# Gated expert bias moved from TensorE products to VectorE in a fused attention and MoE kernel

**Trace summary.** One profiled execution on the slowest core, in us unless ns is written; L12 is line 12 of the kernel. 1 busy time (PEld: TensorE's weight loads), 2 busy tenths in 40 slices (PEclk: granted clock), 3 DMA queues, 4 the chain that ended last, 5 costly groups with the idle time before them and its releaser, 6 DMA issues.

```text
span 1699.3 us, 23071 instructions; the slowest of 8 cores (1695.0 to 1699.3 us)
## 1 busy us (share of the span) xinstructions
PE 1653.4 (97%) x8712; PEld 816.9 (48%) x8864; DVE 410.9 (24%) x1134; ACT 369.0 (22%) x678; POOL 94.1 (6%) x90
## 2 busy tenths in 40 slices
PE   4999999999999999998999999999999999999998
PEld 2445446556465555554444444444444444444443
DVE  4634001212122325354331102112011021120210
ACT  1333330121312121223302203113022040130220
POOL 2212000000000001111000000000000000000000
PEclk8999999999999999999999999999999999999999
DMA  9732001306134246479531110210211202102101
GB/s 199 190 99 88 25 1 47 78 1 139 36 73 101 75 101 140 102 174 225 130 114 38 63 70 18 88 62 22 91 37 63 73 15 87 62 23 89 37 13 62
DMA packets 75164, 133.91 MB, mean 79 GB/s; under 512 B 37016, under 2 KB 45336, under 8 KB 73008
## 3 DMA queue, kind: packets, MB, share of 16 engines
q1 hardware_dynamic: 59344, 109.34, 20.2%
q0 software_dynamic: 15712, 23.09, 9.2%
HBM read 113.49 MB, written 42.01 MB: 92 GB/s over the span
## 4 chain that ended last, share of the span: by engine, by line
PE 95%; DMA 3%; issue 1%; DVE 0%; POOL 0%; SPq 0%; ACT 0%; DVEq 0%; POOLq 0%; ACTq 0%
PE psC L362 26%; PE psB L382 13%; PE psA L382 13%; PE psC L290 9%; PE psA L315 4%; PE psA L314 4%; PE psB L316 4%; PE psB L290 4%; PE psC L276 4%; PE psA L237 3%; PE psB L237 3%; PE psB L276 2%; PE psC L260 2%; DMA wv_s<-wvT 2%; PE ptr L338 1%; PE ptr L224 1%
## 5 line engine op out<-in xcount | busy, mean ns | idle before, releaser
L362 PE MATMUL psC<-lt,w 128*128 128x512 bf16 x2006 | 443.2, 380 | 6.2 <-DMA lt<-ln2t_scr 4.0
L362 PEld LDWEIGHTS psC<-lt,w 128*128 128x128 bf16 x2048 | 200.2, 98 | 247.9 <-issue 9.5
L697 ACT ACTIVATE hT<-psC,b1s 128x512 bf16<-128x512 f32 x256 | 175.9, 687 | 636.1 <-PE psC L362 632.9
L382 PE MATMUL psA<-w,hT 128*128 128x512 bf16 x1002 | 222.9, 379 | 1.2
L382 PE MATMUL psB<-w,hT 128*128 128x512 bf16 x1002 | 222.6, 379 | 1.4 <-issue 0.3
L571 DVE TENSOR_TENSOR hT<-hT,gbc 128x512 bf16<-128x512 bf16 x256 | 107.3, 425 | 305.5 <-ACT hT L697 305.5
L314 PE MATMUL psA<-vK,pT 128*128 128x344 bf16 x528 | 163.1, 309 | 1.8 <-DVE pT L505 1.8
L315 PE MATMUL psA<-vK,pT 128*128 128x344 bf16 x528 | 163.2, 309 | 0.0
L316 PE MATMUL psB<-vK,pT 128*128 128x337 bf16 x528 | 162.1, 307 | 0.0
L290 PE MATMUL psC<-qb,xT 128*128 128x512 bf16 (+3 forms) x748 | 159.8, 362 | 1.1
L382 PEld LDWEIGHTS psB<-w,hT 128*128 128x128 bf16 x1024 | 98.9, 98 | 122.4 <-issue 5.9
(11 more groups left out here) (83 smaller groups left out, 1020.0 us busy)
## 6 DMA issues: line engine op xcount, KB each, us to landing
xb<-x SPq DMA_DIRECT2D x64, 512.0 KB, 4.5
x_scr<-xb SPq DMA_DIRECT2D x32, 512.0 KB, 8.0
xo<-x_scr SPq DMA_DIRECT2D x32, 512.0 KB, 3.2
out<-xo SPq DMA_DIRECT2D x32, 512.0 KB, 2.6
w<-w1s POOLq DMA_DIRECT2D x8, 1024.0 KB, 25.4
ln2t_scr<-lnT SPq DMA_DIRECT2D x32, 256.0 KB, 5.8
w<-w2s POOLq DMA_DIRECT2D x8, 1024.0 KB, 15.2
lt<-ln2t_scr SPq DMA_DIRECT2D x8, 1024.0 KB, 5.7
```

The costliest lines, as they stand in the source:

```text
L362: mm = pe.matmul(psC[:, (hk % 2) * 512:(hk % 2) * 512 + 512], w1[:, kd, hc * 128:(hc + 1) * 128], lt[:, kd, :], start=(kd == 0), stop=(kd ...
L382: pe.matmul(pv[tl % 2][:, half * 512:(half + 1) * 512], lhs, w2[:, hc, half * 512:(half + 1) * 512], start=(p == 0), stop=False)
L697: s.activation(hT[:, hc, :], psC[:, (hk % 2) * 512:(hk % 2) * 512 + 512], AF.Gelu, bias=b1s[:, hc:hc + 1]).then_inc(e_ge, 1)
```

**Starting point.**

- median of 3: 1702.82 us (1702.31 to 1726.84)
- profiled execution: its time, its span: 1700.87 us, 1699.3 us
- spans of the eight cores: 1695.0 to 1699.3 us
- granted TensorE clock, share of full speed: 0.994 to 0.998
- busy: TensorE, VectorE, ScalarE, GpSimd: 1653.4, 410.9, 369.0, 94.1 us
- chain that ended last: TensorE 95%, DMA 3%, issue 1%
- 8-row products (L392): 64, starts from 855.2 to 1694.5 us
- gating of the hidden chunks (L571) on VectorE: 256 of 425 ns
- small product of gates on VectorE (L557): 32 of 232 ns

**Reference program.**

```python
# per sequence: x is [4096, 1024]; float32 in and out
x = x + attention(layernorm(x), Wq, Wk, Wv)      # one head, causal, dk = 1024
y = layernorm(x)
logits = norm(y) @ norm(centroids).T + y @ w_route.T      # 8 experts
gates = top_2_softmax(logits)                             # [token, 8], two of them not zero
h = gelu(einsum('sd,edh->seh', y, w1) + b1)               # 8 x 512 hidden
expert_out = einsum('seh,ehd->sed', h, w2) + b2           # b2: [8, 1024]
x = x + einsum('se,sed->sd', gates, expert_out)
```

**Change tried.** The 8-row products remain only in the first FFN group; in groups two to eight the last of the 64 products closes the sum. The gates of each tile are kept on VectorE's side in SBUF (gtok, one more small operation per tile), and b2, cast to bf16 and broadcast to 128 partitions, is loaded once into the space of the four xb tiles, after their last use. For tiles 4 to 31 VectorE adds, expert by expert, b2 times the token's gate to the residual tile in eight chained operations: for tile 4 ahead of its final addition, for each later tile right after the final addition of the tile before it. One gates load and its semaphore replace two.

```diff
--- before.py
+++ after.py
@@ -123,12 +123,14 @@
         hT, _ = at("hT", [128, 32, 512], BF16, aP)
         wv, _ = at("wv_s", [128, KD, D], BF16, aP)
         wq, _ = at("wq_s", [128, KD, D], BF16, aP + 16384)
-        xb = [at("xb%d" % i, [128, D], F32)[0] for i in range(4)]
+        b2v, aX = at("b2v", [128, NEXP, D], BF16)
+        xb = [at("xb%d" % i, [128, D], F32, aX + 4096 * i)[0] for i in range(4)]
         ln = [at("ln%d" % i, [128, D], BF16)[0] for i in range(2)]
         lnT = [at("lnT%d" % i, [128, D], BF16)[0] for i in range(2)]
         b2s, _ = at("b2s", [NEXP, D], BF16)
         gst, _ = at("gst", [NEXP, 512], BF16)
-        g8 = [at("g8_%d" % i, [NEXP, 512], BF16)[0] for i in range(2)]
+        g8, _ = at("g8", [NEXP, 512], BF16)
+        gtok, _ = at("gtok", [128, NT, NEXP], F32)
         ident, _ = at("ident_s", [128, 128], BF16)
         cmask, _ = at("cmask_s", [128, 128], BF16)
         cw, _ = at("cw_s", [128, 128], BF16)
@@ -186,7 +188,8 @@
         d_w2 = [S("d_w2_%d" % i) for i in range(NEXP)]
         d_lt = S("d_lt")
         d_gb = S("d_gb")
-        d_g8 = [S("d_g8_%d" % i) for i in range(2)]
+        d_g8 = S("d_g8")
+        d_b2v = S("d_b2v")
         d_xi = [S("d_xi%d" % i) for i in range(2)]
         d_os = [S("d_os%d" % i) for i in range(2)]
 
@@ -379,18 +382,19 @@
                             pe.wait_ge(d_w2[hc // 4], 16)
                     lhs = hT[:, hc, tl * 128:(tl + 1) * 128]
                     for half in range(2):
-                        pe.matmul(pv[tl % 2][:, half * 512:(half + 1) * 512], lhs,
-                                  w2[:, hc, half * 512:(half + 1) * 512],
-                                  start=(p == 0), stop=False)
-
-            def expert_bias(gx, tl):
+                        mm = pe.matmul(pv[tl % 2][:, half * 512:(half + 1) * 512], lhs,
+                                       w2[:, hc, half * 512:(half + 1) * 512],
+                                       start=(p == 0), stop=(gx > 0 and p == 31))
+                if gx > 0:
+                    mm.then_inc(e_o, 1)
+
+            def expert_bias(tl):
                 if tl == 0:
-                    pe.wait_ge(d_g8[gx % 2], 16 * (gx // 2 + 1))
-                    if gx == 0:
-                        pe.wait_ge(d_b2, 16)
+                    pe.wait_ge(d_g8, 16)
+                    pe.wait_ge(d_b2, 16)
                 for half in range(2):
                     mm = pe.matmul(pv[tl % 2][:, half * 512:(half + 1) * 512],
-                                   g8[gx % 2][0:8, tl * 128:(tl + 1) * 128],
+                                   g8[0:8, tl * 128:(tl + 1) * 128],
                                    b2s[0:8, half * 512:(half + 1) * 512],
                                    start=False, stop=True)
                 mm.then_inc(e_o, 1)
@@ -438,7 +442,7 @@
                     if s - 2 < NT:
                         turn_ln2(s - 2)
                     expert_out(0, tl, range(16 * part, 16 * part + 16), part == 0)
-                expert_bias(0, tl)
+                expert_bias(tl)
             for gx in range(1, NG):
                 for p in range(32):
                     hidden(gx, p)
@@ -446,7 +450,6 @@
                     turn_gates(31)
                 for tl in range(4):
                     expert_out(gx, tl, range(32), True)
-                    expert_bias(gx, tl)
         blk.tensor(pe_program)
 
 
@@ -554,6 +557,8 @@
                 chain(v.reciprocal(grec[n % 2][:], gsum[n % 2][:]))
                 if n >= 8:
                     v.wait_ge(e_gT, n - 7)
+                v.tensor_scalar(gtok[:, n, :], gated[n % 2][:], grec[n % 2][:], None,
+                                ALU.mult)
                 v.tensor_scalar(gtm[:, n % 8, :], gated[n % 2][:], grec[n % 2][:], None,
                                 ALU.mult).then_inc(e_gt, 1)
 
@@ -570,6 +575,16 @@
                     v.wait_ge(d_gb, 16 * (gx + 1))
                 v.tensor_tensor(hT[:, hc, :], hT[:, hc, :], gbc[:, hc // 4, :],
                                 ALU.mult).then_inc(e_gm, 1)
+
+            def bias_tile(idx):
+                xt = xo[idx % 2]
+                if idx == 4:
+                    v.wait_ge(d_b2v, 16)
+                    v.wait_ge(e_gt, NT)
+                v.wait_ge(d_xi[idx % 2], 16 * (idx // 2 + 1))
+                for e in range(NEXP):
+                    chain(v.scalar_tensor_tensor(xt[:], b2v[:, e, :], gtok[:, idx, e:e + 1],
+                                                 xt[:], ALU.mult, ALU.add))
 
             def out_tile(gx, tl):
                 idx = 4 * gx + tl
@@ -635,7 +650,11 @@
                 if gx == 1:
                     gates_turned(7)
                 for tl in range(4):
+                    if tl == 0 and gx == 1:
+                        bias_tile(4)
                     out_tile(gx, tl)
+                    if 4 * gx + tl + 1 < NT:
+                        bias_tile(4 * gx + tl + 1)
         blk.vector(dve_program)
 
 
@@ -798,6 +817,11 @@
             load_w2(0)
             for n in range(28, NT):
                 ln2_apply(n)
+            gp.wait_ge(e_ln, NT)
+            for i in range(4):
+                gp.wait_ge(d_x2[i], 16 * 8)
+            gp.dma_start(out=b2v[:], in_=b2_h.rearrange("e d -> (e d)").partition_broadcast(128)
+                         .rearrange("p (e d) -> p e d", e=NEXP)).then_inc(d_b2v, 16)
         blk.gpsimd(pool_program)
 
 
@@ -849,9 +873,8 @@
             def load_gates(gx):
                 g = 7 - gx
                 sp.wait_ge(d_gs, 16 * (gx + 1))
-                if gx >= 2:
-                    sp.wait_ge(e_o, 4 * (gx - 1))
-                sp.dma_start(out=g8[gx % 2][:], in_=g_scr[g]).then_inc(d_g8[gx % 2], 16)
+                if gx == 0:
+                    sp.dma_start(out=g8[:], in_=g_scr[g]).then_inc(d_g8, 16)
                 if gx == 0:
                     sp.wait_ge(e_rmm, RING_BASE[NG])
                 else:
```

**Estimate beforehand.** TensorE was taken to bound the kernel where the change acts: 1702.8 us less 14.8 us for 28 dropped pairs, plus 0.3 us, gave 1688 us, 8 in 10 between 1684 and 1696.

**Outcome.** Faster: a run takes 1.0% less time than it did.

The changed kernel took 1684.69 us (median, 1684.08 to 1710.44) against 1702.57 us before, measured again beside it: a ratio of 0.9896 with a 95% interval of 0.9882 to 0.9909. The medians differ by 17.9 us, and the ratio makes 17.7 us. That is within 2% and clear of the measurement's uncertainty. The execution of 1710.44 us is left out of the ratio: two of its cores ran at granted clocks of 0.978 and 0.98, where the cores of the others had 0.994 to 0.998.

A forecast was written before the change was run, and what follows sets the result against it.

The forecast's parts named there:

- TensorE bounds these stages, and the pair lies on the path: In an FFN group's output part the chain of waits never leaves TensorE; all 0.53 us of each pair lies on it.
- A pair is worth 0.53 us, 28 of them 14.8 us: Two 8-row products ending each tile take 0.53 us of its 14.45 us; dropping 28 of 32 pairs saves 14.8 us.
- VectorE needs 11.1 us for the eight operations and 12.4 us per tile, under 13.9 us: Eight added multiply-adds per tile at 1.39 us, plus the 1.23 us addition, stay below TensorE's 13.9 us per tile.
- An addition may come 12 us late before TensorE waits: In the output parts, successive tiles' products use different banks, so VectorE's addition may lag 12 us without making TensorE wait.
- The broadcast load fits; 30 to 60 us, needed near 960 us: The new 2 MB b2 load can start near 885 us, takes 30 to 60 us, and should land before its use.
- The extra gate operation costs 0 to 0.5 us: The extra gate copy in the attention part, 0.23 us a tile on an engine with idle time, costs 0 to 0.5 us.
- The side on which it could have ended slower: a load of over 100 us, and products stretched by 4%: Slow load plus VectorE's SBUF traffic stretching seven groups' output products (16 us): near 1740 us; over 2% slower given 0.03.

**Why the prediction was right, and where it was short.**

The main cause of the outcome is TensorE time. The two 8-row products at the end of every token tile lay on a chain of TensorE work without gaps, and each pair cost it 0.64 us; 28 pairs make 17.9 us, and the measured gain was 17.9 us from median to median (1702.57 to 1684.69 us, ratio 0.9896, interval 0.9882 to 0.9909). With the pairs taken out and nothing put in their place, the kernel took 1683.66 us against 1701.43 us, a ratio of 0.9895: the same gain, so what VectorE does instead costs nothing that can be measured. The forecast was 1688 us, 8 in 10 between 1684 and 1696. The measured time lies 0.7 us inside the lower end: the mechanism was right, the gain was put at 14.8 us and so a sixth too small, and the range held only narrowly.

**TensorE bounds these stages, and the pair lies on the path.** Right. In groups two to eight the chain of waits holds nothing but TensorE's work, before and after, up to the last addition of VectorE.

**A pair is worth 0.53 us, 28 of them 14.8 us.** This was the mis-sized term: a pair cost 0.64 us. 28 x 0.11 = 3.1 us of the 3.3 us between the 1688 us that were forecast and the measured time come from it. A group of four tiles took 1129.58 - 1016.51 = 113.07 us before and 110.50 us after, 2.57 us less, 0.64 us per tile. Of it 0.43 us are two column passes: two ordinary 128-row products in the pair's place cost that much, and the kernel with them took 1695.55 us, 5.8 us less than before. The other 0.21 us is a fixed price of going to 8-row operands and back: with four 8-row products per tile the kernel took 1714.2 us, 12.3 us more than before, which is the two passes of 0.43 us alone (28 x 0.43 = 12.1 us). The pair's row holds about 0.10 us of the fixed price. The other 0.11 us falls on the first product after the pair, and the prediction left it with the 64 products that stay.

The number was in the profile of before. The prediction divided 13.92 us by 64 and took 0.2175 us as the pace of a product, while the hidden products of the same trace ran at (10.74 + 0.05) / 50 = 0.2158 us (a row of 49 and the piece of issue behind it, read as one missing record; in the kernel without the pairs, where none is missing, it is 55.25 / 256 = 0.2158 us). 64 x 0.2158 = 13.81 us, and 14.45 - 13.81 = 0.64 us. The pair's neighbours had to be held against products without such a neighbour. The weight loads show where the time goes. TensorE's weight loads of the kernel before, about a pair (idle before in brackets):

```profile
1085.09 0.10 PEld L382 LDWEIGHTS psA<-w,hT 128*128 128x128 bf16 x1
1085.61 0.11 PEld L392 LDWEIGHTS psA<-b2s,g 8*128 8x128 bf16 x2 [0.42 <-issue]
1086.15 2.92 PEld L382 LDWEIGHTS psB<-w,hT 128*128 128x128 bf16 x15 [0.42 <-issue]
```

Elsewhere a load of 98 ns comes every 0.216 us, so the loads stand idle 0.12 us between two and are hidden behind the products. Ahead of the 8-row loads, and again ahead of the first 128-row load after them, they stand idle 0.42 us. With two 128-row products in the pair's place (L398) there is no such gap:

```profile
987.44 0.31 PEld L398 LDWEIGHTS psB<-w,hT 128*128 128x128 bf16 x2
987.87 2.04 PEld L382 LDWEIGHTS psA<-w,hT 128*128 128x128 bf16 x10
```

That fits weights that are not fetched ahead across the change of shape: two exposed loads of about 0.1 us are the 0.21 us. The cost per visit is shown by the runs; that this is its mechanism is read from these rows and was not tested by itself. The Trainium skill, "TensorEngine Tiling (Array Packing)", Key Properties, says that changing the tiling mode drains TensorE. The two idle times here agree with that, if 8 rows count as another mode than 128, which no run here shows. The Trainium skill, "TensorE: Matmul & The Clock Gate", says in the rules of "Why this matters for your kernels" that a single product of 32 rows takes as long as one of 128. The run with four 8-row products agrees, with 8 rows in place of 32, for each further product (0.216 us), but such a stretch as a whole costs 0.21 us on top.

**VectorE needs 11.1 us for the eight operations and 12.4 us per tile, under 13.9 us.** Right. The eight took 11.00 us, one 1283 ns where the two shorter ones of the attention part led to 1.29 us. VectorE waited 1.67 us of every 13.81 us for TensorE, so a tile takes it 12.1 us. After the fourth tile of a group its gating of the next group's hidden chunks began at 1249.7 us, with TensorE at them since 1237.1 us, and had caught up at 1253.6 us.

**An addition may come 12 us late before TensorE waits.** Right, and it makes the comparison per tile stricter than needed. With the eight operations doubled, the addition of a group's second tile began 9.9 us after that tile's products had ended (1448.99 against 1439.13 us), and TensorE did not wait. In group two it began some 19.5 us after them, and TensorE waited 7.1 us. VectorE took 23.5 us per tile there, and groups three to seven still took 110.50 us each: VectorE lags through the output part and catches up under the 55 us of hidden products. That kernel took 1722.41 us all the same, since in group two TensorE waited those 7.1 us and then ran at a lower clock for some microseconds (9.7 us together), and the last four tiles ended at VectorE's pace, 29.0 us late.

**The broadcast load fits; 30 to 60 us, needed near 960 us.** Right in what follows from it, wrong in size. It landed in 17.0 us from 878.0 us on and was first read at 962.2 us. The loads of 1 MB on that queue were a poor guide to its time. One that started at 287.7 us moved 1.05 MB in some 1040 packets, the broadcast load 2.10 MB in some 144. That the size of the packets made the difference was not tested.

**The extra gate operation costs 0 to 0.5 us.** Not seen. No wait of TensorE ahead of group two grew by more than 0.9 us, and together they went from 33.3 to 33.4 us. The profiled execution of the changed kernel enters group two 2.06 us later than the one before (905.25 against 903.19 us), at a granted clock of 0.94 against 0.96 between 760 and 845 us. The kernel without the pairs, which lacks the extra operation, enters it at 903.80 us. Over all eight cores of these executions the entry lies at 898.8 to 903.1 us before (mean 901.4), 899.0 to 905.2 us after (902.0) and 897.8 to 903.7 us without the pairs (901.1). A cost of some tenths of a microsecond can't be told from such differences.

**The side on which it could have ended slower: a load of over 100 us, and products stretched by 4%.** It did not come. The load took 17 us. Nor did VectorE's traffic in SBUF stretch the products: 64 of them took 13.81 us with VectorE busy for 7% of the output part, for 81% of its last three tiles in the changed kernel, and for 85% of it with the eight operations doubled.

**What to carry to other kernels.**

A small product at the end of a long sum can cost more than its own row: hold the stage's period against as many undisturbed products, because the product after it carries a part. Work that was moved to an engine with idle time cost nothing here as long as it fitted into the period of the whole group, even where it did not fit into that of one tile. But the first tiles, where it cannot start early, and the last, where nothing covers it, have to be checked by themselves. To price what was removed and what was added apart from each other, run the kernel with the removal alone.

**What the runs showed of the hardware.**

- Going from 128-row to 8-row operands and back cost TensorE 0.21 us per visit, with two 8-row products in it and with four (0.64 and 1.07 us in all). Whether it hangs on the rows or on the tensors that hold them was not told apart. Each of the products took 0.216 us for 512 columns, as one of 128 rows did.
- In a wait of 7.1 us the granted clock fell from 1.00 (2.4 GHz) to 0.50 (1.2 GHz). It stayed there from 1007 to 1013 us, with TensorE at work again from 1008.5 us on, and 64 products took 16.25 us instead of 13.81 us. That wait thus cost TensorE 2.4 us more than its own length.
- VectorE at 81% and 85% busy, reading bf16 and float32 and writing float32 in SBUF, did not slow the products of the same stretch by a measurable amount (13.81 us per 64, as with VectorE at 7%).
